# Identity products on TensorE in three passes, and all eleven passes of a software pipeline written out

## What was changed

The loop of four iterations is gone: every engine's program is 11 bodies one after the other, with constants in all waits and addresses. The increments of the semaphore `passed`, which nothing waits for, are gone too. In TensorE's program a helper multiplies the identity by itself (128x128 float32) into the first quarter of a bank that the next real instruction overwrites: 14 products before the first input transposes and 6 before the first prototype projections (pass 0), 14 before the transposes of z1 and 22 before the first window scores (pass 1; these ahead of the wait for the spread keys), and 9 before the transposes of z3 (pass 10).

```diff
-        def iterations(eng, body):
-            for i in range(DEPTH):
-                body(i, range(i + 1))
-            with eng.Fori(DEPTH, PAIRS) as i:
-                body(i, range(DEPTH))
-            for i in range(PAIRS, PAIRS + DEPTH - 1):
-                body(i, range(i - PAIRS + 1, DEPTH))
+        def iterations(body):
+            for i in range(PAIRS + DEPTH - 1):
+                body(i, range(max(i - PAIRS + 1, 0), min(i + 1, DEPTH)))
...
                 for h in hs:
                     dve.wait_ge(max1_ok, after(pair, 2 * NH, b * NH + h + 1))
-                    dve.sem_inc(passed, 1)
                     v.match_replace(S1[:, h % 4, :], top[:, b, h, 0:8], S[:, b, h, :], GONE).then_inc(rep1_ok, 1)
...
+            def keep_busy(n, count):
+                for _ in range(count):
+                    mm(bank(n, 128, 0, 128), ident[:, :], ident[:, :])
...
             def window_scores(w, t):
                 pe.wait_ge(q1T_ok, after(w, 1))
-                pe.wait_ge(kbd1_in, after(w, 16 * NH))
                 b, q = t // 2, t % 2
                 if t == 0:
                     pe.wait_ge(vcA_ok, after(w, 1))
+                    if w == 0:
+                        keep_busy(3, 22)
+                    pe.wait_ge(kbd1_in, after(w, 16 * NH))
...
                 if 1 in live:
                     pe.wait_ge(t2_ok, after(i1, 2, 1))
+                    if live == range(2):
+                        keep_busy(2, 14)
                     turned(2, z1, z1_ok, i1).then_inc(pe_z1, 1)
...
                 if 0 in live:
+                    if live == range(1):
+                        keep_busy(0, 14)
                     inputs_T(i)
...
                 if 3 in live:
                     pe.wait_ge(y2T_ok, after(i3, 2))
+                    if live == range(3, DEPTH):
+                        keep_busy(6, 9)
                     turned(6, z3, z3_ok, i3).then_inc(pe_z3, 1)
...
                 if 0 in live:
                     if live == range(1):
+                        keep_busy(1, 6)
                         pe.wait_ge(w_qkv0, 48)
                     prototypes_qk(i)
```

More of the change, by code:

```diff
@@ L240, in pixart_layers_kernel @@
         id0, id_ok, zero_ok = one("id0"), one("id_ok"), one("zero_ok")
-        passed = one("passed")
         w_rows, w_ln, w_qkv0, w_fold = one("w_rows"), one("w_ln"), one("w_qkv0"), one("w_fold")
@@ L402, in body @@
                     store(i3)
-            iterations(sp, body)
+            iterations(body)
             sp.wait_ge(x4_out, after(PAIRS - 1, 32))
@@ L440, in normalise @@
                 pool.wait_ge(mv_ok, after(pair, 1))
-                pool.sem_inc(passed, 1)
                 g.tensor_scalar(ln[:, 0, :], mv[:, :, 1], eps, None, ALU.add).then_inc(ln_ok, 1)
@@ L570, in body @@
                     shift(i2, 0, 3)
-            iterations(pool, body)
+            iterations(body)
         @block.vector
@@ L848, in body @@
                     x_after_swiglu(i3)
-            iterations(dve, body)
+            iterations(body)
         @block.scalar
@@ L1213, in body @@
                     exps(i2, 0, 2)
-            iterations(act, body)
+            iterations(body)
         @block.tensor
@@ L1483, in router_T @@
                     pe.wait_ge(rlT_ok, after(i, 2, b + 1))
-                    pe.sem_inc(passed, 1)
                     r = back_to(half(1, b, L, NE), rlT[:, b, :])
@@ L1661, in body @@
                     turned(6, y3T, y3T_ok, i3).then_inc(pe_y3t, 1)
-            iterations(pe, body)
+            iterations(body)
 def kernel(**inputs):
```

## The program it belongs to

```python
def layer0(x, anchor, protos):                 # 120 prototypes per sequence
    nx = layer_norm(x, gamma, beta)
    w = softmax((nx @ Wq) @ (protos @ Wk).T * 128 ** -0.5)
    combined = concat([nx, w @ (protos @ Wv), anchor])
    probs = softmax(combined @ router_W + router_b)
    routed = sum over 3 experts of probs[e] * (silu(combined @ e_w1[e] + e_b1[e]) @ e_w2[e] + e_b2[e])
    g = sigmoid(silu(combined @ gate_w1 + gate_b1) @ gate_w2 + gate_b2)
    return x + g * (routed @ out_w + out_b)

def layer1(x, mod, context):
    m = silu(mod) @ w_ada + b_ada              # shifts, scales and gates of three parts
    x = x + gate1 * window_attention(modulate(ln(x)))        # 16 heads, windows of 64, shifted by 32
    x = x + gate2 * topk_cross_attention(modulate(ln(x)), context)  # 16 heads, top 16 of 120 keys
    x = x + gate3 * (silu(a) * b @ w_m2 + b_m2)              # a, b = modulate(ln(x)) @ w_m1, 512 each
    return x
```

## Baseline

| what | before |
|---|---|
| time, median of 3 runs | 534.13 us |
| the profiled execution: its own time, and its span | 532.33 us, 530.3 us |
| PE busy, DVE busy | 422.0 us (80%), 408.0 us (77%) |
| ACT busy, POOL busy | 339.2 us (64%), 260.7 us (49%) |
| granted clock of PE, mean | 0.939 |
| granted clock, 39.75 to 53.00 us and 53.00 to 66.25 us | 0.61 and 0.74 |
| granted clock, 181 to 421 us | 1.00 |
| granted clock, 503 to 517 us | 0.62 |
| PE busy, 39.75 to 66.25 us | 12.28 of 26.5 us |

### Its profile

One profiled execution on the slowest core, in us unless ns is written; L12 is line 12 of the kernel. 1 busy time (PEld: TensorE's weight loads), 2 busy tenths in 40 slices (PEclk: granted clock), 3 DMA queues, 4 the chain that ended last, 5 costly groups with the idle time before them and its releaser, 6 DMA issues. The chain is left out here.

```text
span 530.3 us, 13345 instructions
## 1 busy us (share of the span) xinstructions
PE 422.0 (80%) x3497; PEld 294.5 (56%) x3497; DVE 408.0 (77%) x2038; ACT 339.2 (64%) x798; POOL 260.7 (49%) x436
## 2 busy tenths in 40 slices
PE   2995498869899889888988889879998895666345
PEld 1783275537666766476656656665676554434234
DVE  3222154999899989798989898998999899498900
ACT  1252264747689768777877779767887683566333
POOL 5403013353748384637572767357546563537422
PEclk9996798989999999999999999999999997898568
DMA  8200001000100110011001000101010001000000
GB/s 220 103 1 22 11 18 29 9 21 24 30 10 23 32 30 11 22 30 29 8 22 31 11 25 21 34 1 33 21 36 11 7 21 36 20 2 21 0 2 10
DMA packets 21417, 13.88 MB, mean 26 GB/s; under 512 B 6228, under 2 KB 20874, under 8 KB 21354
## 3 DMA queue, kind: packets, MB, share of 16 engines
q1 hardware_dynamic: 18754, 9.81, 7.2%
q0 software_dynamic: 592, 2.03, 1.2%
q10 hardware_dynamic: 2008, 1.38, 1.0%
HBM read 6.06 MB, written 1.05 MB: 13 GB/s over the span
## 5 line engine op out<-in xcount | busy, mean ns | idle before, releaser
L479 POOL TENSOR_TENSOR E_<-S,top 128x480 f32<-128x480 f32 x64 | 63.8, 1002 | 75.0 <-DVE top L644 74.7
L498 POOL TENSOR_TENSOR P<-E_,rc 128x480 f32<-128x480 f32 x64 | 66.8, 1059 | 20.2 <-DVE E_ L663 13.2
L644 DVE MAX8 top<-S 128x8 f32<-128x120 f32 x256 | 53.4, 271 | 16.7 <-ACT S L962 16.4
L656 DVE MATCH_REPLACE8 Sb<-top,S 128x120 f32<-128x120 f32 x256 | 65.6, 268 | 0.0
L648 DVE MATCH_REPLACE8 S<-top,S 128x120 f32<-128x120 f32 x256 | 65.5, 267 | 0.0
L1223 PE MATMUL ps<-kbdc,qcT 128*128 128x480 f32 x128 | 61.2, 589 | 0.7 <-ACT qcT L1065 0.7
L652 DVE MAX8 top<-S 128x8 f32<-128x120 f32 x256 | 53.1, 270 | 0.0
L1226 PE MATMUL ps<-ident,P 128*120 128x128 f32 x256 | 42.0, 297 | 11.8 <-POOL P L498 11.3
L1226 PEld LDWEIGHTS ps<-ident,P 128*120 128x120 f32 x256 | 31.9, 149 | 27.3 <-issue 15.9
L1223 PE MATMUL ps<-kbd,q1T 128*64 128x512 f32 x128 | 35.6, 662 | 12.0 <-issue 11.9
L469 POOL TENSOR_TENSOR u<-u,sa 128x256 f32<-128x256 f32 x32 | 24.9, 779 | 40.2 <-ACT u L954 36.9
(11 more groups left out here) (207 smaller groups left out, 1045.8 us busy)
## 6 DMA issues: line engine op xcount, KB each, us to landing
kbd<-k1T SPq DMA_DIRECT2D x128, 8.0 KB
kbdc<-kcT SPq DMA_DIRECT2D x128, 7.5 KB
ew<-in_L_xcond_e_w ACTq DMA_DIRECT2D x1, 1152.0 KB
xM<-xA SPq DMA_DIRECT2D x8, 128.0 KB, 2.1
xB<-xM SPq DMA_DIRECT2D x8, 128.0 KB
c<-in_ctx SPq DMA_DIRECT2D x8, 120.0 KB, 2.1
vcM<-vcA SPq DMA_DIRECT2D x8, 120.0 KB, 2.8
vcB<-vcM SPq DMA_DIRECT2D x8, 120.0 KB, 2.5
```

Of the source, the lines that this page charges most:

```text
L479: g.tensor_tensor(E_[:, h:h + 4, :], S[:, b, h:h + 4, :], top[:, b, h:h + 4, 0:1].to_broadcast([L, 4, LC]), ALU.subtract) \
L498: g.tensor_tensor(P[:, b, h:h + 4, :], E_[:, h:h + 4, :], rc[:, h:h + 4, None].to_broadcast([L, 4, LC]), ALU.mult).then_inc(P_ok, 1)
L644: v.max(top[:, b, h, 0:8], S[:, b, h, :]).then_inc(max1_ok, 1)
L656: v.match_replace(Sb[:, h, :], top[:, b, h, 8:16], S1[:, h % 4, :], GONE).then_inc(rep2_ok, 1)
```

## Measured

New time over old: 0.9606, so faster.

The changed kernel takes 513.36 us (median of 4 runs, 511.07 to 513.71) against 533.99 us before (median of 4 runs, 532.37 to 535.26): ratio 0.9606, 95% interval 0.9568 to 0.9645, so 20.6 us won where 14.6 us were forecast. The profiled execution has a span of 511.9 us after 530.3 us.

The account below looks back on a forecast made before the run. DVE was taken to bound the full passes and a single chain through PE, norms and DMAs passes 0, 1 and 10. Terms 8.0 + 3.3 + 2.0 + 1.3 = 14.6 us gave 519.5 us, range 515 to 525.5 us.

Parts of the forecast that it names:

- 8.0 us by the loop: Four-iteration loop: writing it out removes three jumps back at 2.65 us each, 8.0 us won.
- 6.6 us by the identity products: TensorE's clock raised earlier by filler products: 3.3 us in pass 0, 2.0 in pass 1, 1.3 in the last.
- The feared stall of written-out code: Rival: the four former loop passes each stall 5.5 us for instructions, 22 us, about 541 us; chance of slower 0.02.
- the dropped increments give nothing where DVE is already full: Full passes, bounded by DVE: removing the unused semaphore increments wins nothing; no size in the sum.
- The forecast of 3.3 us for these products: Pass 0: PE reaches the upper clock near 12 to 13 us instead of about 23 us, 3.3 us won.
- In passes 1 and 10 the forecast of 3.3 us: Pass 1: window scores 1.1 us and projections after the norm about 0.9 us; pass 10: 1.3 us.
- the 1.3 us forecast: Last pass (10), granted clock 0.62: 1.3 us expected from the products there.

## Looking back

### Why the prediction missed: increments that were not free

Measured were 513.36 us for 533.99 us, 20.6 us won; the prediction had 519.5 us with a range of 515 to 525.5 us, and 14.6 us to be won: 8.0 us by the loop, 6.6 us by the identity products, nothing by the dropped increments.

**The main cause of the gain is the loop, and that step held.** The kernel before jumped back three times, and each jump left VectorE, the fullest engine, idle for 2.5 to 2.7 us with nothing to wait for but issue; the other engines then waited for VectorE. The prediction read 2.65 us a jump from the distance of one instruction in consecutive passes (54.89 us with a jump, 52.24 us without) and summed 8.0 us. The kernel with its passes written out and nothing else changed took 523.44 us against 532.93 us, 9.5 us less, so that the loop has nearly half of the 20.6 us. In the profiled executions the five full passes take 259.6 us for 269.0 us: the three distances that held a jump are shorter by 3.24, 2.74 and 3.11 us, 9.1 us together, and the two others by 0.3 us. The three gaps themselves sum to 7.7 us. The forecast came out low because 52.24 us was a slow pass to compare with; a full pass of the written-out kernel takes 51.92 us on average. The Trainium skill (Runtime: NRT & Kernel Launch, Instruction fetch mechanics) says that a taken branch to code outside the fetched stretch stalls the engine until that code is fetched, and that straight code is fetched ahead. The gaps of 2.5 to 2.7 us that vanish with the loop agree with it; no run here tells fetching from other costs of a jump.

**The feared stall of written-out code did not come.** The prediction's rival had a stall of 5.5 us, a price for which it showed no row, in each of the four passes that were a loop, and 541 us. Those passes take 51.1 us each in the changed kernel, less than any of the five full passes before (52.02 to 55.03 us).

**The step that failed: "the dropped increments give nothing where DVE is already full".** DVE is VectorE. The prediction put this term at nothing and showed no row for it; the increments gave 4.1 us by the medians where no product runs (523.44 to 519.3 us) and 7.5 us where the products run (520.83 to 513.36 us). For the top-16 selection the step is right: in the kernel before, four MAX8 take 0.83 us with increments between them and 0.83 us without, and with the 104 increments a pair of the selection put back alone the changed kernel took 513.8 us. It is wrong for the 15 others of a pass, most of which stand behind a wait for what the same engine or another has just made. With those 15 alone put back the kernel took 518.4 us, 5.0 us more, and with all of them 520.83 us, 7.5 us more. A full pass shows it with less scatter: it takes 51.08 us without increments, 51.25 us with the 104, 51.79 us with the 15 and 51.96 us with all, so 0.16 us, 0.71 us and 0.87 us more. The timelines show one at work. These are the kernel before and then the changed kernel, where the aggregation waits for the statistics just ahead of it:

```profile
185.59 0.48 DVE L631 BATCH_NORM_STATS2 st<-xA 128x6 f32<-128x128 f32 x2
186.21 0.25 DVE L635 BATCH_NORM_AGGREGATE mv<-st 128x2 f32<-128x6 f32 x2
```

```profile
128.96 0.48 DVE L623 BATCH_NORM_STATS2 st<-xA 128x6 f32<-128x128 f32 x2
129.47 0.25 DVE L626 BATCH_NORM_AGGREGATE mv<-st 128x2 f32<-128x6 f32 x2
```

From start to start it is 0.62 us with the increment and 0.51 us without. Four such places make 0.44 us of a full pass; the other 0.27 us of the 0.71 us are not traced to an instruction. On the short chains the increments stand in a row through VectorE and GpSimd: in pass 1 the way from the transposes of th, the gate's output, to those of z1, the output of the next norm, took 5.93 us before and 5.59 us after, and 5.83 us with the 15 back. A busy share of 77% of the span says nothing of what an engine's queue does between two instructions: that can still be on the path.

**The products were sized at 6.6 us; the medians give them less, and what they gave differed with the clock from one execution to the next.** The medians give all products together 2.6 us with the increments in place (523.44 to 520.83 us) and 5.9 us without them (519.3 to 513.36 us). In pass 0 the mechanism worked: the first projection took 0.67 us for 1.19 us. The forecast of 3.3 us for these products took the upper level as kept from there on, and that differed between executions. These are PE's timelines of the changed kernel and then of the one with the 104 increments of the selection back, which has the same instructions up to here (the selection starts in pass 3), at a router product and at the transposes of th, both in pass 1:

```profile
20.33 1.06 PE L1210 MATMUL ps<-evT,rw 128*3 128x256 f32 x2
...
36.13 0.38 PE L1213 MATMUL ps<-ident,th 128*128 128x128 f32 x2
```

```profile
19.18 0.59 PE L1215 MATMUL ps<-evT,rw 128*3 128x256 f32 x2
...
34.49 0.38 PE L1218 MATMUL ps<-ident,th 128*128 128x128 f32 x2
```

PE was busy for 2.94 and 2.95 us of the 4 us from 16 to 20 us; the granted clock of that stretch was 0.74 in the first and 1.00 in the second. A third kernel, the one that keeps the products of pass 0 alone, has the same instructions up to the transposes of th as well; it had 0.57 and reached the transposes at 37.42 us. Without products they start at 37.94 us. So the products of pass 0 gave 0.5, 1.8 and 3.5 us in three profiled executions, and the forecast of 3.3 us is what they give where the upper level is kept. Of the 5.9 us of the medians it is not settled how much is theirs: 2.9 us of the difference between the two profiled executions arose at a late landing of keys that no product touches.

**In passes 1 and 10 the forecast of 3.3 us was too high.** The 36 products of pass 1 end 2.08 and 2.39 us before the real work, and in the changed kernel the twelve window scores behind them took 4.27 us for 4.31 us. Without the products of passes 1 and 10 the kernel took 514.36 us, 1.0 us from the changed kernel and inside the spread of both. Here too the clock differed: with the same instructions and nearly the same gaps, 2.08 and 2.42 us, the kernel with the 104 increments back ran the projections of h1T in 1.30 us for 2.04 us and the window scores in 2.80 us. Little of that reached the path: from the transposes of th to VectorE's first copy xA of the attention result took 43.20 us in the changed kernel and 42.42 us in that one, against 42.51 us without any product and 42.83 us with those of pass 0 alone. In pass 10 the stretch from VectorE's last copy xA to the end took 78.2 us for 78.0 us before, but it hides two parts. Up to the transposes of y2, ahead of the nine products, it took 1.0 us longer (58.7 for 57.7 us), with PE at its lower level from 480 to 490 us. From there to the end it took 19.5 us, and 19.4 us in the kernel with the 104 increments back, against 19.9 and 20.0 us in the two kernels that have neither those nine products nor the increments: some 0.5 us of the 1.3 us forecast.

The clock over the gap in pass 1, by windows of the changed kernel (stretch, its length, busy us and count of PE, PE's weight loads, DVE, ACT and POOL, then granted clock, DMA share, GB/s):

```profile
36.00:40.00 4.00, 3.64 (x33) 3.45 (x31) 2.82 (x10) 0.27 (x1) 0.27 (x2) 1.00 0.05 16
40.00:44.00 4.00, 1.29 (x3) 0.76 (x4) 0.73 (x4) 0.81 (x2) 3.62 (x11) 0.72 0.17 49
44.00:48.00 4.00, 4.00 (x14) 3.23 (x13) 0.00 (x0) 1.39 (x3) 0.39 (x1) 0.50 0.04 8
```

PE was busy for 3.64 of the first 4 us, mostly with products, and for 1.29 of the next 4, in which the clock fell; then its real work, the projections of h1T, ran at 0.50.

The sum as it should have read: 9.5 us for the loop, 4.1 to 7.5 us for the increments, 2.6 to 5.9 us for the products. By either order of the two last it is 19.5 or 19.6 us, which is the way from 532.93 to 513.36 us; the kernel before was 1.1 us slower beside the changed one. Which of the two has the 3.3 us between the ends of their ranges is open, as the medians of four runs each scatter by 1 to 2 us.

### What to carry to other kernels

Read the cost of a loop from the distance of one instruction in consecutive passes, with and without a jump between them; here that gave 8.0 us of the 9.5 us measured, as the pass taken for comparison was itself a slow one. Do not take an instruction of the queue as free because an engine is busy: look whether the next real instruction waits for a result that has only just come, since there even an unused increment cost 0.11 us, while 104 in the selection, where four instructions of a kind follow each other, cost 0.14 us together. Do not count on one value for filler work for TensorE's clock: those of pass 0 gave 0.5, 1.8 and 3.5 us up to one mark in pass 1, and where those of pass 1 ended 2 us ahead of the real work, that work ran at the lower level in one execution and partly at the upper in another. Judge fillers by the time of the next step on the path, in several executions.

### What the runs showed of the hardware that was not expected

- A semaphore increment as an instruction of its own costs about 0.11 us on VectorE ahead of an instruction that waits for the one just before it, and between 1 and 2 ns on average in the top-16 selection (0.14 us for 104).
- Only VectorE shows a gap of 2.5 to 2.7 us at the jump back; ScalarE and TensorE wait for VectorE's result there (2.74 us and 2.29 us at 224 us in the kernel before).
- The clock's course differs between executions of equal and nearly equal programs. With the same instructions up to there, fillers among them, three kernels were granted 0.57, 0.74 and 1.00 from 16 to 20 us. The twelve records of the conditions product in pass 0 took 2.59 us in the kernel that was only written out and 1.62 us in the one without products and increments, neither of which had any filler. The Trainium skill (TensorE: Matmul & The Clock Gate, Part 1) says that the number of first matmuls at the lower level varies from run to run of one kernel. These two agree in kind, though they differ in the increments and so are not one kernel. The runs of the kernel without products spread over 5.0 us (516.5 to 521.46), those of the written-out kernel over 0.8 us.
- The granted clock is listed as 1.00 for the first 20 us of the kernel before, although its matmuls there take the time of the lower level (1.19 us for what later takes 0.70 us). In the first microseconds the durations are to be read, not the listed clock.
